# Two Mamba layers with two feed-forward layers on one core: a new set of places for the steps in five queues

## What was changed

Nearly all slots of the table `SLOT` get new numbers; nothing else in the source changes. The steps are the same, and which products go to GpSimd is the same. By the new numbers some neighbours in a queue change places, and the banks are handed out anew. The diff is cut to the entries that are spoken of below.

```diff
-    "conv": (-158, -118, -71, -59, -18, -17, -12, 20, 23, 30),
+    "conv": (-139, -125, -107, -103, -59, -35, -22, -9, -9, 44),
...
-    "keep_x": (-113, -11, 54, 196, 305),
-    "project_dt": (-72, -7, 32, 196, 304),
+    "keep_x": (-108, 1, 56, 189, 308),
+    "project_dt": (-114, -34, 46, 206, 301),
...
-    "lost": (-86, -13, 58, 197, 312),
-    "log": (-80, 19, 70, 207, 312),
-    "delta": (-70, 20, 71, 222, 313),
-    "delta_u": (-70, 21, 81, 225, 322),
-    "times_b": (-117, -117, -94, -86, -74, -68, -17, -2, 30, 37, 38, 44, 53, 57, 59, 83, 104, 124, 128, 136, 142, 142,
...
-    "c_pool": (5, 24, 24, 24, 24, 27, 27, 33, 33, 33, 33, 33, 33, 33, 93, 93, 145, 145, 145, 145, 145, 172, 172, 172,
...
+    "lost": (-116, 3, 62, 188, 326),
+    "log": (-104, 18, 67, 193, 333),
+    "delta": (-96, 21, 80, 195, 339),
+    "delta_u": (-60, 22, 81, 218, 341),
+    "times_b": (-107, -92, -54, -23, -20, -3, 11, 29, 32, 34, 38, 45, 49, 63, 66, 83, 97, 124, 129, 131, 137, 137,
...
+    "c_pool": (-41, 23, 23, 23, 23, 31, 31, 35, 35, 35, 35, 35, 35, 35, 86, 86, 140, 140, 140, 140, 140, 167, 167,
...
-    "route": (209, 281, 465, 570, 681),
-    "top2": (220, 285, 478, 553, 700),
-    "route_exp": (220, 289, 484, 597, 727),
...
+    "route": (211, 274, 464, 578, 676),
+    "top2": (221, 287, 477, 557, 782),
+    "route_exp": (222, 286, 484, 579, 768),
...
-             615, 628, 679, 708, 758, 761),
...
-             597, 622, 730, 743, 756, 760),
...
+             608, 643, 674, 674, 759, 769),
...
+             599, 659, 766, 768, 779, 798),
```

More of the change, by code:

```diff
@@ L131 @@
 SLOT = {
-    "make_a": (-139,),
-    "constants": (-14,),
-    "conv": (-158, -118, -71, -59, -18, -17, -12, 20, 23, 30),
-    "conv_silu": (-137, -113, -48, -35, 3, 12, 31, 47, 47, 62),
-    "conv_u": (6, 9, 31, 50, 60, 67),
-    "project_x": (-72, -20, -4, 185, 295),
-    "keep_x": (-113, -11, 54, 196, 305),
-    "project_dt": (-72, -7, 32, 196, 304),
[L140 to L143, removed]
@@ L144 @@
-    "lost": (-86, -13, 58, 197, 312),
-    "log": (-80, 19, 70, 207, 312),
-    "delta": (-70, 20, 71, 222, 313),
-    "delta_u": (-70, 21, 81, 225, 322),
-    "times_b": (-117, -117, -94, -86, -74, -68, -17, -2, 30, 37, 38, 44, 53, 57, 59, 83, 104, 124, 128, 136, 142, 142,
[3 rows of a table removed]
-    "c_pool": (5, 24, 24, 24, 24, 27, 27, 33, 33, 33, 33, 33, 33, 33, 93, 93, 145, 145, 145, 145, 145, 172, 172, 172,
[3 rows of a table removed]
-    "sum_half": (25, 54, 109, 130, 184, 192, 224, 266, 282, 315, 362, 390, 419, 453, 473, 508, 533, 627),
@@ L157 @@
[L157 to L169, removed]
-    "route": (209, 281, 465, 570, 681),
-    "top2": (220, 285, 478, 553, 700),
-    "route_exp": (220, 289, 484, 597, 727),
-    "route_w": (223, 291, 481, 600, 745),
-    "gate": (65, 95, 124, 127, 154, 165, 176, 184, 214, 216, 229, 230, 234, 241, 250, 250, 281, 286, 294, 297, 319,
-             319, 325, 341, 349, 366, 378, 389, 423, 443, 445, 446, 465, 465, 476, 480, 488, 505, 509, 511, 573, 604,
-             615, 628, 679, 708, 758, 761),
@@ L177 @@
-    "tanh": (92, 110, 117, 128, 167, 172, 174, 189, 219, 221, 230, 240, 241, 247, 256, 266, 284, 293, 303, 311, 319,
-             323, 332, 334, 357, 371, 381, 385, 424, 436, 436, 447, 482, 487, 488, 493, 497, 507, 518, 521, 557, 597,
-             597, 622, 730, 743, 756, 760),
-    "silu": (100, 106, 122, 129, 162, 170, 176, 190, 220, 224, 233, 240, 247, 252, 259, 282, 289, 293, 310, 310, 323,
-             325, 330, 339, 358, 370, 387, 390, 426, 437, 443, 451, 479, 491, 492, 499, 502, 509, 521, 525, 554, 634,
-             659, 660, 660, 660, 660, 660),
@@ L183 @@
[L183 to L195, removed]
@@ L196 @@
-    "down": (141, 149, 205, 207, 276, 306, 341, 398, 399, 401, 462, 463, 531, 584, 660, 808),
-    "add_down": (153, 216, 282, 316, 353, 418, 419, 476, 541, 611, 732, 776),
+    "make_a": (-135,),
+    "constants": (-6,),
+    "conv": (-139, -125, -107, -103, -59, -35, -22, -9, -9, 44),
+    "conv_silu": (-127, -118, -28, -22, 0, 11, 36, 45, 45, 64),
+    "conv_u": (5, 12, 45, 48, 50, 70),
+    "project_x": (-119, -102, 10, 191, 298),
+    "keep_x": (-108, 1, 56, 189, 308),
+    "project_dt": (-114, -34, 46, 206, 301),
@@ new lines @@
+    "dt_abs": (-94, 9, 64, 205, 317),
+    "dt_exp": (-85, 17, 69, 207, 317),
+    "dt_more": (22, 22, 76, 207, 317),
+    "dt_ln": (-53, 29, 94, 215, 317),
+    "lost": (-116, 3, 62, 188, 326),
[3 more added lines that the diff above has]
+    "times_b": (-107, -92, -54, -23, -20, -3, 11, 29, 32, 34, 38, 45, 49, 63, 66, 83, 97, 124, 129, 131, 137, 137,
[3 rows of a table added]
+    "c_pool": (-41, 23, 23, 23, 23, 31, 31, 35, 35, 35, 35, 35, 35, 35, 86, 86, 140, 140, 140, 140, 140, 167, 167,
[3 rows of a table added]
@@ new lines @@
+    "sum_half": (10, 67, 106, 121, 180, 195, 229, 260, 275, 306, 355, 390, 422, 449, 473, 506, 548, 642),
+    "gate_y": (63, 73, 120, 130, 184, 197, 242, 271, 316, 321, 367, 387, 446, 454, 492, 514, 561, 640),
+    "gate_stats": (-125, -22, 163, 218, 425, 477),
+    "gate_aggr": (-125, -14, 167, 221, 425, 477),
+    "gate_power": (-125, -109, 152, 193, 429, 477),
+    "gate_silu": (-29, -15, 183, 230, 446, 486),
+    "turn_y": (81, 129, 206, 269, 320, 405, 459, 515, 657),
+    "add_y": (76, 138, 203, 273, 327, 403, 457, 524, 677),
@@ new lines @@
+    "ffn_stats": (79, 140, 204, 274, 334, 403, 466, 526, 694),
+    "ffn_aggr": (79, 140, 207, 277, 334, 404, 466, 526, 761),
+    "ffn_power": (58, 135, 184, 281, 339, 403, 463, 517, 801),
+    "ffn_norm": (87, 151, 214, 281, 342, 412, 471, 529, 745),
+    "turn_x": (81, 149, 207, 270, 344, 420, 463, 526, 674),
+    "keep_xt": (89, 154, 215, 281, 349, 419, 473, 553, 745),
+    "route": (211, 274, 464, 578, 676),
+    "top2": (221, 287, 477, 557, 782),
+    "route_exp": (222, 286, 484, 579, 768),
@@ new lines @@
+    "route_w": (222, 294, 481, 588, 784),
+    "gate": (101, 101, 109, 111, 175, 176, 177, 180, 212, 217, 225, 225, 230, 234, 245, 263, 274, 274, 281, 298, 312,
+             314, 325, 331, 354, 356, 369, 374, 425, 432, 438, 444, 464, 466, 484, 485, 494, 499, 500, 521, 594, 602,
+             608, 643, 674, 674, 759, 769),
+    "tanh": (94, 107, 112, 126, 164, 173, 179, 184, 218, 226, 230, 244, 245, 246, 256, 272, 284, 288, 302, 310, 319,
+             319, 328, 342, 363, 369, 374, 380, 430, 439, 443, 451, 480, 484, 488, 489, 503, 507, 509, 527, 577, 589,
+             599, 659, 766, 768, 779, 798),
@@ new lines @@
+    "silu": (100, 106, 117, 128, 163, 178, 180, 188, 221, 227, 235, 244, 245, 252, 258, 277, 293, 294, 301, 309, 323,
+             325, 328, 346, 365, 370, 378, 393, 426, 437, 440, 452, 479, 481, 492, 493, 503, 509, 511, 535, 577, 625,
+             655, 676, 676, 676, 676, 676),
+    "up": (104, 113, 115, 121, 175, 175, 175, 184, 222, 226, 229, 229, 233, 237, 252, 256, 278, 287, 288, 299, 314,
+           319, 325, 326, 354, 360, 368, 376, 433, 439, 442, 449, 470, 474, 485, 492, 498, 507, 513, 518, 549, 601,
+           629, 648, 684, 730, 741, 767),
@@ new lines @@
+    "keep_up": (133, 133, 133, 134, 134, 165, 169, 169, 226, 239, 240, 243, 245, 245, 245, 267, 294, 294, 303, 303,
+                303, 303, 303, 331, 362, 362, 373, 389, 389, 389, 452, 455, 486, 487, 487, 487, 487, 487, 487, 524,
+                524, 524, 650, 659, 659, 659, 779, 779),
+    "hidden": (103, 127, 130, 130, 164, 170, 181, 192, 193, 228, 231, 236, 244, 252, 264, 283, 285, 296, 301, 311,
+               325, 326, 330, 347, 356, 371, 371, 379, 439, 447, 450, 450, 478, 486, 498, 500, 504, 518, 523, 552,
+               597, 636, 651, 652, 787, 789, 801, 803),
@@ L198 @@
+    "turn_h": (243, 245, 256, 261, 271, 275, 307, 327, 329, 346, 347, 383, 491, 500, 507, 521, 537, 589, 650, 658,
+               658, 788, 797, 806),
+    "keep_h": (255, 259, 261, 271, 290, 293, 318, 331, 331, 351, 363, 399, 495, 515, 518, 539, 549, 557, 689, 720,
+               726, 798, 798, 805),
+    "down": (140, 141, 206, 206, 269, 302, 336, 395, 405, 416, 460, 461, 521, 592, 665, 806),
+    "add_down": (155, 216, 280, 318, 345, 401, 412, 476, 553, 668, 776, 792),
 }
```

## The program it belongs to

```python
    def step(state, inp):                      # _ssm_forward, 256 steps, 16 states for each of 256 channels
        d, b, c, u = inp
        dA = jnp.exp(d[..., None] * A)
        state = state * dA + (d * u)[..., None] * b[:, None, :]
        y = jnp.einsum('bdn,bn->bd', state, c)
        return (state, y)
    ...
    y = (y + D[None, :, None] * u) * silu(z)   # z is the normalised x

    x = x + _L0_xattn_ref(ctx_1024, _layernorm(x, axis=-1), ...)
    x = x + _L0_ffn_ref(_layernorm(x, axis=-1), ...)     # silu(x wg) * (x wu) wd, 1024 hidden
    x = x + _L1_xattn_ref(ctx_1024, _layernorm(x, axis=-1), ...)
    x = x + _L1_ffn_ref(_layernorm(x, axis=-1), ...)     # 8 experts of 176, weights of the best 2
```

## Baseline

| what | before |
|---|---|
| time, median of 3 runs | 375.26 us (374.81 to 376.79) |
| profiled execution, own time | 375.06 us |
| its span | 373.3 us |
| busy: TensorE / VectorE / GpSimd / ScalarE | 323.1 / 298.6 / 276.5 / 252.4 us |
| mean granted TensorE clock | 0.959 |
| one product by B on GpSimd (L1172, mean of 72) | 2.12 us |
| one product by C on GpSimd (L1185, mean of 21) | 2.36 us |

### Profiler output for the unedited kernel

One profiled execution on the slowest core, in us unless ns is written; L12 is line 12 of the kernel. 1 busy time (PEld: TensorE's weight loads), 2 busy tenths in 40 slices (PEclk: granted clock), 3 DMA queues, 4 the chain that ended last, 5 costly groups with the idle time before them and its releaser, 6 DMA issues.

```text
span 373.3 us, 5594 instructions
## 1 busy us (share of the span) xinstructions
PE 323.1 (87%) x1732; PEld 222.0 (59%) x1732; DVE 298.6 (80%) x424; ACT 252.4 (68%) x538; POOL 276.5 (74%) x197
## 2 busy tenths in 40 slices
PE   2839698559879989989879998999999999999896
PEld 1614233247667557545645656788777766776665
DVE  1274978998999999989989769899898889894140
ACT  2599897876845899886747976574667595652341
POOL 0129998999899999799968999997999746230201
PEclk9987989759999999999999999899999999999999
DMA  7279637953864422036334520735130023000000
GB/s 243 99 188 272 246 81 177 343 223 94 193 122 113 112 55 67 2 80 149 109 83 99 119 49 1 160 75 106 29 80 8 16 49 105 3 15 16 0 16 15
DMA packets 33438, 37.44 MB, mean 100 GB/s; under 512 B 3288, under 2 KB 31896, under 8 KB 32640
## 3 DMA queue, kind: packets, MB, share of 16 engines
q1 hardware_dynamic: 33120, 36.81, 37.8%
q10 hardware_dynamic: 288, 0.26, 0.2%
HBM read 18.97 MB, written 1.31 MB: 54 GB/s over the span
## 4 chain that ended last, share of the span: by engine, by line
PE 39%; DVE 6%; ACT 4%; issue 4%; POOL 1%; POOLq 0%; ACTq 0%; DVEq 0%
PE gen L697 12%; PE gen L692 8%; PE gen L728 5%; PE gen L717 4%; PE yps L646 3%; PE hp L697 2%; PE hp L728 1%; DVE ring L974 1%; ACT hp L843 1%; PE gen L708 1%; DVE ring L981 1%; DVE hp L974 1%; PE gen L676 1%; ACT xn L865 1%; PE yps L641 1%
## 5 line engine op out<-in xcount | busy, mean ns | idle before, releaser
L1172 POOL TENSOR_TENSOR ring<-spread,bcrep 128x1024 f32<-128x1024 f32 (+2 forms) x72 | 151.5, 2121 | 6.0 <-DMA spread<-val 5.5
L843 ACT ACTIVATE hp<-spread,par 128x256 f32<-128x256 f32 (+2 forms) x288 | 115.0, 444 | 24.9 <-DVE ring L981 16.7
L974 DVE TENSOR_TENSOR_SCAN hp<-hp,ring 128x1024 f32<-128x1024 f32 (+2 forms) x51 | 99.8, 1956 | 3.5 <-POOL ring L1172 3.1
L697 PE MATMUL gen<-w,xnt 128*128 128x352 f32 x224 | 71.9, 466 | 5.3 <-DVE th L1041 2.4
L1192 POOL TENSOR_TENSOR hid<-th,upc 128x352 f32<-128x352 f32 (+1 forms) x25 | 26.5, 1062 | 53.3 <-ACT upc L905 20.5
L697 PEld LDWEIGHTS gen<-w,xnt 128*128 128x128 f32 x224 | 40.7, 190 | 29.2 <-ACT upc L905 3.8
L974 DVE TENSOR_TENSOR_SCAN ring<-hp,ring 128x1024 f32<-128x1024 f32 x21 | 47.9, 2283 | 8.5 <-ACT hp L843 6.4
L981 DVE TENSOR_TENSOR ring<-hp,bcrep 128x1024 f32<-128x1024 f32 (+1 forms) x51 | 53.6, 1050 | 0.7
L1185 POOL TENSOR_TENSOR ring<-ring,bcrep 128x1024 f32<-128x1024 f32 x21 | 49.4, 2361 | 1.6 <-DVE ring L974 1.6
L890 ACT ACTIVATE th<-gen 128x352 f32<-128x352 f32 (+1 forms) x42 | 21.3, 509 | 24.4 <-PE gen L697 16.3
L609 PE MATMUL gen<-ctxt,hid 128*128 128x512 f32 (+1 forms) x64 | 30.2, 634 | 7.3 <-DVE hid L1108 7.3
(11 more groups left out here) (118 smaller groups left out, 416.8 us busy)
## 6 DMA issues: line engine op xcount, KB each, us to landing
spread<-val SPq DMA_DIRECT2D x112, 128.0 KB, 2.4
bcrep<-bc_rows SPq DMA_DIRECT2D x32, 256.0 KB, 6.5
w<-w_t SPq DMA_DIRECT2D x3, 1408.0 KB, 8.9
spread<-val SPq DMA_DIRECT2D x32, 64.0 KB, 2.0
xs<-x SPq DMA_DIRECT2D x2, 512.0 KB, 7.8
wg<-w_gate_t SPq DMA_DIRECT2D x1, 1024.0 KB, 5.2
wu<-w_up_t SPq DMA_DIRECT2D x1, 1024.0 KB, 7.0
wd<-w_down_t SPq DMA_DIRECT2D x1, 1024.0 KB, 9.0
```

The costliest lines, as they stand in the source:

```text
L697: last = nc.tensor.matmul(ps[:, 0:EC], tokens(p)[:, k, i * P:(i + 1) * P], w[:, k, EC * c:EC * (c + 1)], start=(k == 0), stop=(k == KX - 1))
L843: ins = nc.scalar.activation(states(hp[k % 2][:], p, n)[:, m, :], spread[:, g, 0, h, 0:n], ACT.Exp, scale=aneg[:, a:a + 1])
L974: nc.vector.tensor_tensor_scan(by_b if c_on_pool(k) else tile, tile, by_b, 0.0, ALU.mult, ALU.add)\
L1172: ins = nc.gpsimd.tensor_tensor(to, spread[:, g, 1, h, 0:n].unsqueeze(1).to_broadcast([P, NM, n]), rows_bc(p, 0), ALU.mult)
```

## Expected

No single engine was taken to bound the kernel; only waits could change. The terms summed as 375.3 - 0.4 - 1.7 = 373.2 us, with a range of 368.0 to 378.0 us.

## Timing with the edit

Run time stayed within half a per cent, down by 0.38%.

| what | before | after |
|---|---|---|
| median, 20 executions each | 375.28 us | 373.87 us |
| lowest to highest | 372.71 to 376.79 us | 372.45 to 374.88 us |
| profiled execution, own time / span | 375.06 / 373.3 us | 374.13 / 372.3 us |

The ratio is 0.9962, with a 95% interval of 0.9949 to 0.9975: 0.38% or 1.4 us faster.

The account below looks back on a forecast made before the run.

Parts of the forecast that it names:

- The size of the start: Start of the kernel: -0.4 us for all scans and -1.7 us from the second unit's earlier delta chain.
- first term: First scan: `keep_x` of the second unit (0.38 us on ScalarE) comes behind the first decays, -0.4 us for all scans.
- the larger term: Second unit's delta chain: one product by B less ahead on GpSimd, about 2.3 us earlier, good half kept, -1.7 us.
- The other exchanges cancel: Whole kernel: the many other exchanges of neighbours in the queues were taken to cancel, with no time counted.
- the table loads: End, ScalarE: router's exponential moves between two Silus, up to two more 1.28 us loads; last Silu waits for TensorE, 0 counted.
- The strongest rival: From 200 us: new banks and exchanges make TensorE wait, two loads add 2.6 us; about 378.5 us; slower had chance 0.24.

Follow-up runs that it names:

- one exchange at 233 us: Kernel before with the second group of `turn_h` transposes of the fourth pass's hidden tile moved ahead of the fifth pass's first gate group: 374.81 us, ratio 0.9981.

## Looking back

### Why the prediction came out near, and where it was wrong

**The main cause.** The kernel is 1.4 us faster (375.28 to 373.87 us, ratio 0.9962) as the rest of larger terms of both signs, and the largest gains do not lie at the start. With the new places at the start alone, up to the first norm of the first pass, it took 372.82 us, ratio 0.9946: -2.0 us. The new places between about 85 and 225 us took 3.6 us back (with all places up to there the ratio was 1.0041), and those from 225 us on brought 3.0 us again (1.0041 to 0.9962; 1.3 us when made alone). The prediction had said 373.2 us: 2.1 us from the start, nothing at the end, and everything else cancelling. Where the time goes is seen when the scans are followed through the traces. The table gives how far each kernel's scan is ahead (-) or behind (+) the same scan of the kernel before, counted in each trace from VectorE's first step of the delta chain, and how long one gate group of TensorE (the fifth pass's first, at about 233 us) takes.

| places changed | first scan of the second pass (63.82 us before) | scan at 233.66 us | scan at 249.95 us | end | gate group |
|---|---|---|---|---|---|
| none | 0 | 0 | 0 | 0 | 3.33 us |
| the start | -1.42 | -0.56 | -1.97 | -2.23 | 1.97 us |
| the start, GpSimd alone | +0.67 | +0.44 | +0.47 | +0.49 | 3.57 us |
| the start, the other three engines | -1.58 | -0.78 | -2.19 | -2.47 | 1.97 us |
| all up to 225 us | -1.42 | +0.55 | +0.91 | +0.84 | 3.50 us |
| all from 225 us | -0.96 | -0.57 | -1.68 | -2.93 | 1.89 us |
| one exchange at 233 us | -0.21 | +0.15 | -0.94 | -1.37 | 1.97 us |
| all | -1.35 | +0.24 | -0.87 | -2.12 | 1.89 us |
| all, one step at 150 us put back | -1.29 | -0.54 | -1.65 | -2.91 | 1.89 us |

In the trace of the full change nothing of the start is left at 234 us (+0.24 us); 1.1 us come between 234 and 250 us, where the gate group is shorter, and 1.2 us behind that, which only the three kernels with the new places from 225 us on have (1.2 to 1.3 us, against at most 0.4 us). Each row is one execution. The rows for the places from 225 us and for the one exchange, which have the old start, are at -0.57 and +0.15 us at 234 us, so differences of some tenths of a us there mean nothing.

**The size of the start came out by luck.** 2.1 us were forecast, and 2.0 us were measured with the start alone. But in the trace of that kernel only 0.56 us of lead are left at 234 us, and 1.4 us come from the gate group, which the prediction did not have. Its first term, the first scan 0.4 us earlier since `keep_x` goes behind the decays, came as 0.27 us (14.93 us from VectorE's first step of the delta chain before, 14.66 us after).

**The mechanism of the larger term failed.** The prediction let GpSimd set the second unit's delta chain: one product by B less ahead of it, 2.3 us earlier, a good half kept (the 1.7 us that it added up are three quarters). The chain's transfers did start 1.9 us earlier, from the same VectorE step (55.03 - 17.87 = 37.16 us before, 54.29 - 19.04 = 35.25 us after). But with GpSimd's places alone the kernel took 376.19 us, ratio 1.0023: GpSimd stood idle 2.66 us until ScalarE's logarithm was there. The logarithm hangs on TensorE's `project_dt`, which the prediction named without a price. It said that this step moves ahead of two of four convolutions; the trace has 24 matmuls of the convolutions ahead of it before and 16 after, three convolutions and two, and it starts 3.2 us earlier (23.07 us from the same VectorE step before, 19.83 us after), the logarithm 1.9 us (32.31 and 30.40 us). And the earlier chain was not kept: the first scan of the second pass comes 44.60 us behind that step in the full change, and 44.37 us with the places of TensorE, ScalarE and VectorE alone, where the chain was not earlier at all. That last kernel took 373.71 us, ratio 0.9969. What moved its scan from 45.95 us is a transfer that landed 2.5 us after its issue instead of 4.3 us, and two other executions with the old start had 44.99 and 45.74 us. So the times show that the start's gain came with the order on those three engines, and the traces that most of it arises at 233 us. Which of their exchanges carries it was not tried, and GpSimd's own share on top, 0.9969 to 0.9946, is inside the intervals.

**"The other exchanges cancel" held only as a sum.** They are +3.6 us and -3.0 us, not small terms. One of them is known: moving one aggregation of a norm behind a product by C at 150 us cost 1.2 us by the ratios (0.9962, and 0.9930 when it was put back), and 0.9 us from scan to scan in the traces, because its last add, on two columns, then ran into GpSimd's sum of a delta chain and took 1.47 us instead of 0.21 us. It ended at 152.30 us, GpSimd's sum at 152.27 us. The Trainium skill, SBUF — State Buffer, "Who interferes with whom", says that VectorE and GpSimd share a pair of ports which the first to issue holds for its whole instruction, and counts `tensor_scalar` among the operations that can take the pair; by that rule the add waits for GpSimd's sum, and the trace agrees.

**Another part is TensorE's clock, and it is only half explained.** In the trace of the kernel before, TensorE waits 1.25 us for the fifth pass's normalised rows and 0.42 us for their transpose, and the gate group behind that runs at the lower level, 3.33 us. In the trace after, the same group takes 1.89 us. These are the two levels, 1.2 and 2.4 GHz, in the windows of the kernel before and after:

```profile
232.00:236.00 4.00, 3.58 (x15) 2.87 (x15) 3.96 (x4) 3.31 (x8) 4.00 (x3) 0.72 0.47 108
```

```profile
232.00:236.00 4.00, 2.72 (x20) 2.36 (x19) 4.00 (x5) 3.09 (x8) 3.94 (x5) 1.00 0.34 77
```

The column ahead of the last two is the granted clock. The difference is 1.4 us in the group, and in the table all six kernels with a group of 1.9 to 2.0 us gain 1.1 to 1.4 us between 234 and 250 us, while the two others with a group of 3.5 us or more gain nothing. Between the kernel with the start alone and the one with all places up to 225 us the traces differ by 3.1 us at the end, of which 1.8 us arise in this stretch. What decides the level is open: with the start alone and with GpSimd's places alone TensorE's steps and its waits of 1.25 and 0.42 us there are those of the kernel before, and the group takes 1.97 us in one and 3.57 us in the other. Exchanging two steps right there gave 0.7 us (374.81 us, ratio 0.9981). So this stretch follows the moment of arrival as much as the order around it. How many of the unprofiled executions have it stays open too. Their mean clock does not tell: of 28 executions of the kernel before, the 17 at 0.959 took 375.35 us on average and the seven at 0.963 took 374.36 us, but of the 20 after, the four at 0.959 were among the fastest, 372.62 us on average, and the 13 at 0.963 took 374.15 us.

**The end was right on the table loads.** The two more came, and cost nothing: from the last transposed tile (L875) to the end of the last add it is 353.02 to 370.96 us before and 352.07 to 370.02 us after, 17.9 us both times. What the other new places from 225 us on brought, the 1.2 us behind 250 us in the table, belongs to the exchanges that were to cancel; which of them it is was not tried.

**The strongest rival did not come in that form.** New waits from 200 us on, 378.5 us, had been named. Places did cost more than 3 us, but those up to 225 us, and those behind it gained. Part of that cost is a stretch behind 225 us all the same, the gate group at the lower clock level.

### What to carry to other kernels

When only an order changes, the net says little: cut the change along the time axis, run the parts, and the terms show; here the start alone is at least as fast as the whole (0.9946 against 0.9962, inside the intervals), and the part behind it costs 3.6 us. Then follow a recurring step through both traces: a gain that was measured with one part need not arise there, and the start's arose in good part 150 us later. A queue that gets its turn earlier gains nothing while another engine's result is later still, so follow a chain's last releaser before pricing one queue. And keep short VectorE steps such as this add ahead of, not inside, GpSimd's long instructions: the profile shows such a wait as the short step's own duration (1.47 us for 0.21 us) and not as idle time, so it has to be looked for by shape.

### What the runs showed of the hardware that was not expected

An add on 128 x 2 elements (L1010) took from 0.17 to 1.63 us in the kernel before. Of the eleven such adds ten began while a GpSimd instruction was running, and each of the ten ended 0.02 to 0.03 us behind the end of that instruction; the eleventh, with GpSimd idle, took 0.17 us. Together the eleven were busy for 9.9 us, where eleven times 0.17 us would be 1.9 us. And one gate group of eight matmuls took 1.89 or 3.33 us at the same place of the program, with the same steps and waits of TensorE ahead of it in two kernels that took 1.97 and 3.57 us, which makes gains of 1 us hard to assign from one trace.
